# Three-part attention on one core: TensorE's loops over pairs of heads written out, and the last weighted sum of a pair set one slot at a time

## What was changed

TensorE's `Fori` over groups of four pairs and its written-out last group become one Python loop over 32 pairs, in both attentions. The weighted sum of a pair's last key tile, two halves, moves: the first half from behind the next pair's first slot (a call of `side_by_side`) to the same place, and the second half from directly behind the first to behind the next pair's second slot. Other engines' programs are unchanged.

```diff
--- before.py
+++ after.py
@@ -1163,29 +1163,34 @@
                         if ahead is not None:
                             maxima(*ahead, kt, a, half)
 
-                def pair(it, u, ahead, ahead_next, last):
-
-                    p = it * RING + u
-                    later = lambda n: (it + (u + n) // RING, (u + n) % RING)
-                    second = later(2) if ahead else None
-                    third = later(3) if ahead_next else None
+                def pair(p):
+
+                    u = p % RING
+                    ahead = (p + 2) // RING, (p + 2) % RING
+                    if p + 2 >= PAIRS:
+                        ahead = None
+                    last = p == PAIRS - 1
                     for kt in range(TB):
                         if kt:
-                            side_by_side(p, u, kt, 0, second, last)
+                            side_by_side(p, u, kt, 0, ahead, last)
                             weigh(p, u, kt - 1, 0)
-                        side_by_side(p, u, kt, 1, second, last)
+                        elif p:
+                            weigh(p - 1, (u - 1) % RING, TB - 1, 0)
+                        side_by_side(p, u, kt, 1, ahead, last)
                         if kt:
                             weigh(p, u, kt - 1, 1)
+                        elif p:
+                            weigh(p - 1, (u - 1) % RING, TB - 1, 1)
                         if kt == TURN and not last:
                             turn_maxima(p + 1, (u + 1) % 2, at.exp_done.at(p, at.before[None] + 1))
-                    if third is not None:
-                        s = at.loaded[third[1]]
-                        pe.wait_ge(s.handle, s.at(third[0], 16 * LOADS))
+                    third = (p + 3) // RING, (p + 3) % RING
+                    if p + 3 < PAIRS:
+                        pe.wait_ge(at.loaded[third[1]].handle, at.loaded[third[1]].at(third[0], 16 * LOADS))
+                    else:
+                        third = None
                     if not last:
                         pe.wait_ge(at.mrow_ready.handle, at.mrow_ready.at(p + 1, 32))
                         side_by_side(p + 1, (u + 1) % RING, 0, 0, third)
-                    weigh(p, u, TB - 1, 0)
-                    weigh(p, u, TB - 1, 1)
 
                 for u in range(2):
                     s = at.loaded[u]
@@ -1200,11 +1205,10 @@
                 pe.wait_ge(at.loaded[2].handle, at.loaded[2].at(0, 16 * LOADS))
                 pe.wait_ge(at.mrow_ready.handle, at.mrow_ready.at(0, 32))
                 side_by_side(0, 0, 0, 0, (0, 2))
-                with pe.Fori(0, PAIRS // RING - 1) as it:
-                    for u in range(RING):
-                        pair(it, u, True, True, False)
-                for u in range(RING):
-                    pair(PAIRS // RING - 1, u, u < 2, u < 1, u == RING - 1)
+                for p in range(PAIRS):
+                    pair(p)
+                weigh(PAIRS - 1, RING - 1, TB - 1, 0)
+                weigh(PAIRS - 1, RING - 1, TB - 1, 1)
 
 
             with pe.Fori(0, ROUNDS) as it:
```

## The program it belongs to

```python
# first attention, x: (4, 1024, 128), H = 16, Dh = 8
logits = jnp.einsum('bhqd,bhkd->bhqk', q, k) * Dh ** (-0.5)
logits = jnp.where(causal_mask, neg, logits)
attn = softmax(logits)
out = jnp.einsum('bhqk,bhkd->bhqd', attn, v)
x = x + layernorm(out.transpose(0, 2, 1, 3).reshape(B, T, D) @ Wo.T)
# then a mixture of experts, then the second attention
score = jnp.einsum('bhqd,bhkd->bhqk', q, k) / np.sqrt(8)     # q, k, v: (4, 16, 1024, 8)
context = jnp.einsum('bhqk,bhkd->bhqd', softmax(score), v)
# then three layers with low-rank parts
```

## Where the time went without the edit

| | |
|---|---|
| time, median of 3 runs | 1913.63 us |
| profiled execution | 1917.38 us, span 1915.8 us, mean granted clock 0.874 |
| busy | TensorE 1555.1 us (81%), VectorE 1344.5 us (70%), ScalarE 1162.8 us (61%) |
| from 1200 to 1300 us (second attention) | TensorE 95.51 us busy, VectorE 94.63, ScalarE 90.37, granted clock 0.97 |
| scores (L1131) idle before, by "issue" | 44.1 us in 15 pieces, the longest 3.5 us |
| scores (L1131) idle before, by the DMA of the maxima's rows | 15.1 us in 14 pieces, the longest 2.0 us |
| chain that ended last | TensorE 62%, VectorE 13%, issue 7%, ScalarE 5% of the span |

### One profiled run, no edit

The page is one execution under the profiler, slowest core; times in us unless marked ns, Lnnn a source line. Parts: engine busy times, 40 slices in busy tenths (PEclk is TensorE's granted clock), DMA queues, the critical chain, the costliest instruction groups (busy, mean ns, idle before and its releaser), DMA issues.

```text
span 1915.8 us, 43755 instructions
## 1 busy us (share of the span) xinstructions
PE 1555.1 (81%) x14368; PEld 640.0 (33%) x14376; DVE 1344.5 (70%) x1884; ACT 1162.8 (61%) x2355; POOL 170.5 (9%) x416
## 2 busy tenths in 40 slices
PE   3588988898999489747975699999999999975655
PEld 2344444444444244334432122222222222213332
DVE  3656767676674344664456798999989989907776
ACT  4346767676676232243223398898988989973444
POOL 4300000000010000020001000000000000000000
PEclk9669989899897679977996699999999999997878
DMA  4421111111110300032003111111101101021000
GB/s 109 144 46 35 33 33 32 35 30 34 28 39 11 92 1 1 1 47 54 0 0 45 23 30 25 29 27 24 32 25 30 26 24 32 15 51 45 10 12 22
DMA packets 104540, 63.63 MB, mean 33 GB/s; under 512 B 69600, under 2 KB 85168, under 8 KB 104336
## 3 DMA queue, kind: packets, MB, share of 16 engines
q1 hardware_dynamic: 100976, 57.46, 12.6%
q0 software_dynamic: 1616, 1.89, 0.4%
q10 hardware_dynamic: 1744, 1.45, 0.3%
HBM read 40.03 MB, written 19.92 MB: 31 GB/s over the span
## 4 chain that ended last, share of the span: by engine, by line
PE 62%; DVE 13%; SPq 9%; issue 7%; ACT 5%; DMA 3%; ACTq 1%; DVEq 0%; POOL 0%; POOLq 0%
PE bank L1153 21%; PE bank L1131 18%; PE bank L1280 3%; PE wide L1266 3%; SPq L443 3%; PE bank L1266 3%; SPq L404 3%; DVE negm L898 3%; PE wide L1099 2%; ACT Pr L677 2%; SPq L402 2%; DVE st L815 2%; DVE qk L881 2%; PE wide L1046 2%; DMA Qop<-mst 1%
## 5 line engine op out<-in xcount | busy, mean ns | idle before, releaser
L898 DVE TENSOR_REDUCE negm<-wide 128x1 f32<-128x1024 f32 (+3 forms) x896 | 952.7, 1104 | 201.5 <-PE wide L1080 145.6
L677 ACT ACTIVATE Pr<-bank 128x512 f32<-128x512 f32 (+3 forms) x1792 | 883.3, 552 | 219.3 <-PE bank L1080 106.4
L1131 PE MATMUL bank<-Qop,Kop 51*128 51x512 bf16 (+3 forms) x1984 | 572.7, 357 | 71.8 <-issue 44.1
L1099 PE MATMUL wide<-Kop,Qop 48*128 48x512 bf16 (+3 forms) x1792 | 553.9, 386 | 49.1 <-DVE negm L898 40.9
L1153 PE MATMUL bank<-Pr,Vop 128*32 128x256 f32 (+1 forms) x6912 | 563.5, 390 | 6.7 <-ACT Pr L677 4.5
L1131 PEld LDWEIGHTS bank<-Qop,Kop 51*128 51x128 bf16 x1984 | 146.6, 95 | 426.2 <-ACT Pr L677 312.1
L1153 PEld LDWEIGHTS bank<-Pr,Vop 128*32 128x32 f32 x6912 | 146.5, 110 | 245.5 <-issue 129.2
L1099 PEld LDWEIGHTS wide<-Kop,Qop 48*128 48x128 bf16 x1792 | 126.6, 95 | 106.3 <-DVE negm L898 80.9
L1046 PE MATMUL wide<-ident,xn 128*128 128x128 f32 x128 | 30.3, 422 | 107.7 <-DVE xn L833 107.7
L1080 PE MATMUL bank<-masks,identb 64*128 64x128 bf16 (+1 forms) x512 | 105.6, 214 | 0.0
L1080 PE MATMUL wide<-masks,identb 64*128 64x128 bf16 (+1 forms) x512 | 105.2, 214 | 0.0
(11 more groups left out here) (212 smaller groups left out, 1590.8 us busy)
## 6 DMA issues: line engine op xcount, KB each, us to landing
ctxT<-cst SPq DMA_DIRECT2D x256, 18.0 KB
scr_0q<-parts SPq DMA_DIRECT2D x4, 768.0 KB, 4.0
scr_0k<-parts SPq DMA_DIRECT2D x4, 768.0 KB, 5.3
Qop<-scr_0q SPq DMA_DIRECT2D x64, 48.0 KB
Kop<-scr_0k SPq DMA_DIRECT2D x64, 48.0 KB
scr_1q<-parts SPq DMA_DIRECT2D x64, 48.0 KB, 2.3
scr_1k<-parts SPq DMA_DIRECT2D x64, 48.0 KB, 2.3
Qop<-scr_1q SPq DMA_DIRECT2D x64, 48.0 KB
```

What stands on the lines that cost most here:

```text
L677: act.activation(by_head(Pr[kt % 4])[:, a, c:c + n], at.bank[e][:, 0:n], ACT.Exp)\
L898: dve.tensor_reduce(negm[u % 2][:, heads[0]:heads[-1] + 1, qt], src, AX.X, ALU.max, negate=True)\
L1099: last = pe.matmul(w[:, 0:m], Qop[u][rows, tok(qt)], Kop[u][rows, c:c + m], start=True, stop=not diag)
L1131: last = pe.matmul(at.bank[e][:, c:c + n[par]], Kop[u][rows, tok(kt)], q, start=True, stop=not diag)
```

## Forecast, written ahead of the run

Three engines were taken as near their limit in the second attention (VectorE 95%, ScalarE 90%, TensorE 95% busy). The sum was 1913.6 - 70 + 5 + 19 + 6 = 1873.6, so 1874 us, range 1848 to 1925.

## On the chip

New time over old: 1.0131, so slower.

The changed kernel took 1941.39 us, the median of 4 runs (1933.18 to 1946.59), beside 1915.95 us for the kernel before: a ratio of 1.0131, with a 95% interval of 1.0089 to 1.0174. It is slower by 25 us, where 40 us faster was forecast. The profiled execution took 1933.18 us, with a span of 1931.6 us. The other three were 6 to 13 us longer, at a lower mean granted clock (0.864 to 0.870, against 0.871), and no trace tells where.

A forecast was written before the change was run, and what follows sets the result against it.

The forecast's parts named there:

- Fourteen loop ends of TensorE, 5 us each, 70 us.: Seven TensorE loop ends in each attention, each a 3 us instruction wait then half clock, would go, saving 70 us.
- ScalarE's own loop end, hidden now, may show: I allow 5 us in all.: At the end of ScalarE's loop, a cost hidden in the kernel before might appear, adding 5 us in all.
- The moved slot: 0.6 us in 31 changes, 19 us; 0.2 us in the causal attention, 6 us.: At pair changes ScalarE would idle for the later last weighted sum, adding 19 us, and 6 us in the causal attention.
- The strongest way to slower: the clock halves at every change, 1967 us.: About 1.2 us idle at every pair change would halve TensorE's clock; about 3 us each gives 1967 us; slower overall 0.21.

## Afterwards

### Why the prediction was wrong

**The main cause.** The change makes the kernel 25 us slower (1941 us beside 1916) because the moved half of the last weighted sum now ends behind the scores of blocks 2 and 3, while ScalarE has to evict that sum before it may turn to those blocks. ScalarE then idles at every change of pair, TensorE waits behind it, and in the last pair of the second attention TensorE's clock falls to half as well. The slot moved alone, with all loops kept, took 1966 us, 3.0% more than before; TensorE's loops written out alone took 1878 us, 1.8% less. With ScalarE's eviction put behind blocks 2 and 3, and the moved slot kept, the kernel took 1874 us.

**"Fourteen loop ends of TensorE, 5 us each, 70 us."** The total was near, and in part by luck. With both engines' loops written out and the slot not moved, the causal attention was 33.5 us shorter and the second 33.6 us, 67 us together. But of the fourteen waits of about 3 us that were counted, two stand ahead of the first scores of an attention (3.43 us ending at 119.7 us, 3.35 us from 1080.49 to 1083.8 us in the kernel before, which was taken for the first end of the second attention), and both are still there, 3.44 and 3.35 us, with the loops written out. Twelve were loop ends, and they cost some 5.6 us each. Comparing an iteration as a whole (79.8 us) with four plain pairs (74.7) had caught the half clock behind the wait as well as the wait of 3 us; without it the price would have been too low.

**"ScalarE's own loop end, hidden now, may show: I allow 5 us in all."** This step failed. With only TensorE's loops written out the second attention became 13.0 us shorter, not 33.6: ScalarE's loop end took back 20.6 us. With the slot moved too it costs 28 us: six pairs of 23.8 us where a plain one takes 19.2. The profile before does not show it: TensorE's own wait at the same change of pair was longer, and ScalarE's idle time is put down to TensorE there; in the changed kernel it shows as 2.26 us of "issue" ahead of an exponential, with 3.26 us of idle time of TensorE behind it. The first pair of every four therefore stayed at 23.8 us (23.7 before). In the causal attention nothing came back (469.1 us with TensorE's loops written out, 468.5 with ScalarE's too), and its trace shows no such wait. One difference that the trace shows would fit. From one branch of ScalarE to the next, waits and register work included, it has 246 instructions in the causal attention and 310 in the second; TensorE has 1825 and 1758, weight loads counted, and waits in both; VectorE has 104 and 136, and went from its last reduction before a loop end to the next (1361.61 to 1362.07 us, one reciprocal between) without idle time. The Trainium skill, Runtime: NRT & Kernel Launch, section Instruction fetch mechanics, says that each engine's instructions are fetched ahead in order, in blocks of 256, and that a taken branch whose target is no longer in the two blocks at hand waits for a fetch. The order of these lengths does not contradict it (246 and below without a wait, 310 and above with one), but no run varied the length of a body by itself, so that cause is argued and not shown.

**"The moved slot: 0.6 us in 31 changes, 19 us; 0.2 us in the causal attention, 6 us."** The mechanism was right, and so was the size at a plain change of the second attention: its pairs went from 18.50 to 19.18 us, 0.68 us each, 21 us in all, and ScalarE's idle time ahead of the eviction went from 0.16 to 0.84 us. The term as a whole was mis-sized: 25 us were forecast, and the moved slot cost 55 us with all loops kept, 63 us with TensorE's written out and 66 us with both written out (the last two between batches). Two things made the difference. The last pairs of the second attention ran at half clock, for which the sum had nothing: 11 us in the profile of the changed kernel, 26 us where both last pairs fell. And the causal attention lost 10 to 19 us and not 6, because ScalarE's idle time ahead of its evictions there went from nothing to 0.43 or 0.53 us at nearly every change, 15 us in all, where 0.2 us each had been put. Two of these changes in the changed kernel, ScalarE:

```profile
213.71 0.60 ACT L697 ACTIVATE cst<-bank 128x512 f32<-128x512 f32 x1 [0.43 <-PE bank L1153]
...
228.35 0.60 ACT L697 ACTIVATE cst<-bank 128x512 f32<-128x512 f32 x1 [0.53 <-PE bank L1153]
```

TensorE over the whole causal attention shows the same (start and end in us, length, TensorE's busy time; the granted clock is third from the end). First with TensorE's loops written out alone, then the changed kernel:

```profile
125.00:607.50 482.50, 454.83 (x6479) 222.74 (x6475) 341.40 (x368) 353.45 (x825) 40.90 (x162) 0.95 0.12 31
```

```profile
125.00:626.00 501.00, 458.32 (x6471) 225.27 (x6463) 341.22 (x368) 357.11 (x825) 40.68 (x162) 0.92 0.12 30
```

Of the 18.5 us between them, 15.0 are idle time of TensorE (27.7 and 42.7 us) and 3.5 are busy time, at a somewhat lower clock. With both engines' loops written out, without and with the moved slot:

```profile
125.00:606.50 481.50, 452.34 (x6479) 224.01 (x6475) 341.31 (x368) 352.59 (x825) 40.69 (x162) 0.94 0.13 31
```

```profile
125.00:615.50 490.50, 452.36 (x6471) 224.68 (x6463) 341.00 (x368) 355.10 (x824) 40.65 (x162) 0.94 0.12 31
```

Here clock and busy time are equal, and all 9.0 us are idle time.

**"The strongest way to slower: the clock halves at every change, 1967 us."** This happened in part. At a plain change of the second attention, with about 1 us of idle time, the clock stayed up, and so the plain pairs are only 0.68 us longer. But in the last two pairs, where TensorE no longer makes maxima for a later pair, 0.9 us of idle time could be enough, and the clock did not come back before the attention's last scores. To slower the forecast gave 21%.

**The sum again.** In the profiled execution of the changed kernel the terms come out as: loop ends of TensorE -67 us (forecast -70), ScalarE's loop ends +28 (forecast +5), plain changes of the second attention +21 (forecast +19), causal attention +19 (forecast +6), last pair at half clock +11 (forecast nothing). Together that is +12 us where -40 were forecast, and the two attentions measured 12.5 us longer than before (488.0 and 633.4 us, against 502.0 and 606.9). The other stages, which the change does not touch, were 3 us longer. The remaining 10 us up to the 25 of the medians lie in executions that were not profiled.

**What stays open.** Why the clock falls at one change and not at another of the same length: in the changed kernel TensorE was idle for 0.89 us ahead of each of the last four pairs, and the clock fell only at the last; with ScalarE's loops written out too it fell one pair earlier, behind the same 0.89 us. With the old order restored at the last change alone the kernel took 1959 us, and there too the clock fell one change earlier; that run shows that the fall doesn't hang on the last change, and no more. The 7 us by which its causal attention was longer than the changed kernel's, with all changes but one alike, also show how far the causal attention of one profile can be from another's.

### What to carry to other kernels

Before an idle stretch is counted as gained, look at every engine that is idle in the same stretch and ask what it would do without it: another engine's loop end, hidden under a longer one, takes its place, so loops that end together are to be written out together (1878 us with TensorE's written out, 1853 with ScalarE's too). When work is moved later in one engine's order, look at the place in the other engine's queue where its result is awaited, and at what stands behind it there: moving the eviction by two exponentials was worth 67 us, as much as all loop ends of TensorE together. And price idle time where an engine has less work than elsewhere, such as in the last passes of a pipeline, by what the clock does there.

### What the runs showed of the hardware

In the second attention of the kernel before, each of six waits of TensorE of about 3 us was followed by 3 to 7 us at a granted clock of 0.50, and then full clock again, in pairs that make scores, maxima and weighted sums. Behind waits of 2.3 us, with TensorE's loops written out alone, the clock fell at four of six, and those pairs took 22.1 to 23.2 us; at the other two it stayed up, and they took 20.7. In the last pairs, with scores and weighted sums alone, the clock fell behind 0.89 us of idle time and stayed at 0.50 for the whole pair, although TensorE is shown busy without a gap, and a pair took about 30 us. Behind 0.67 us of idle time, with both engines' loops written out and the slot not moved, the same work ran at 1.00 and took 18.4 us. TensorE's lines at such a change, first the changed kernel, then the other:

```profile
1699.17 0.39 PE L1131 MATMUL bank<-Qop,Kop 51*128 51x512 bf16 x1 [0.89 <-ACT Pr L677]
```

```profile
1626.24 0.39 PE L1131 MATMUL bank<-Qop,Kop 51*128 51x512 bf16 x1 [0.67 <-ACT Pr L677]
```

The two levels are 2.4 and 1.2 GHz. The Trainium skill, TensorE: Matmul & The Clock Gate, section Part 1: The HAM clock gate, names the same two and says that the low one is the default and activity releases it. The trace agrees on the two levels (1.00 and 0.50) and on the return behind a loop's end. It does not agree in the last pair, where TensorE is shown busy for all of 1705 to 1725 us and the clock stayed at 0.50; the measurement decides.

A loop's end cost ScalarE 2.0 to 2.5 us of waiting for instructions with 310 instructions from branch to branch and nothing that shows with 246, and TensorE 2.7 to 3.5 us, in the kernel before, with 1758 and 1825.
